# A graph network on one NeuronCore: one-hot rows made a group ahead, and the sums on TensorE split around the products

## The chip, the cores and the metric

One NeuronCore of a Trainium2 chip runs the whole program. The metric is the device time of one execution in microseconds (us). The names used here: TensorE (PE in the profile) does the matrix products, VectorE (DVE) the elementwise work and reductions, ScalarE (ACT) the activations, GpSimd (POOL) issues the indirect DMAs, SyncE (SP) issues plain DMAs.

## The reference

Four graph layers run one after another over 100000 nodes with 16 features and up to 50000 edges, each with a residual connection and a layer norm ahead of it:

```python
edge_index = jnp.stack([src, dst])
h = relu(layernorm(x)); x = x + L0(h)   # messages x[src]*edge_weight*weight, summed by dst
h = relu(layernorm(x)); x = x + L1(h)   # 16 basis matrices per edge, from edge_attr_2, summed by src
h = relu(layernorm(x)); x = x + L2(h)   # two edge convolutions (edge_attr_8), forward and reversed, 8 columns each
h = relu(layernorm(x)); x = x + L3(h)   # tensor product with edge_attr_8, silu, summed by src, then a node update
```

In each layer every edge makes a message of 16 numbers, and the messages of one target node are added (a segment sum).

## The kernel before

The edges have been sorted into 128 partitions of 448 places. In each layer's edge loop the 448 places are taken in 56 **groups** of 8 (`G`), four groups to a turn of the loop (`RING`), 14 turns (`ROUNDS`). In what follows k is the group in hand. The engines run as separate programs that meet only at semaphores; each goes through its own instructions in the order in which they are written. For one group:

- SyncE fetches the edges' records (`rec`), three groups ahead or more. GpSimd gathers the rows of the source nodes with 8 indirect DMAs (`gather`, L464).
- TensorE transposes the gathered rows (L589, into `psT`), and ScalarE copies the result to SBUF as `featT` (`features`, L769; L766 in layer 2). `bandT` and `bandS` are the semaphores of these two steps. Layer 0 has neither.
- TensorE multiplies `featT` by the layer's weights (`product`, L562): four products in layers 1 and 2, two in layer 3. They go by turns into the two halves of `psP`, so product m waits until VectorE has used product m-2 (semaphore `used`). In layer 2 `root_products` (L578) follow.
- VectorE multiplies each product by the edge's coefficients (L1147 in layer 1, L1160 in layer 2, L1175 in layer 3), reduces (L1152, L1168, L1180), and spreads the message over a one-hot of 14 columns (`spread_out`, L1104, 128x1792). In layer 3 ScalarE puts a silu (L791) between the reduction (semaphore `preact`) and the spread, and VectorE does `run` of the group before while it waits for that.
- ScalarE makes the **one-hot rows** of the group, 8 matrices of 128x128 in `at_lo` (`partition_of`): eight activations at L749 and one over 128x1024 at L753. `at_lo` has two buffers, one for even and one for odd groups, so this waits (semaphore `summed`) until TensorE has done all the sums of the group two before the one that it is made for.
- TensorE multiplies one-hot row and spread message (`sums`, L553, 8 of them, 128x224, in two halves of 4) **for the group before**, into `psK`, after the products of the group in hand.
- VectorE adds each of these sums to a running total (`run`, L1122, 8 instructions), again for the group before, and SyncE stores the totals to HBM (L366).

In the trace every fp32 matmul leaves two records, so "L562 x4" is two products and "L553 x16" is eight sums.

## Time and profile before

| | |
|---|---|
| median of three executions | 5087.49 us (5068.58 to 5103.22) |
| profiled execution | 5089.95 us, its span 5088.2 us |
| VectorE busy | 2884.8 us, 57% |
| TensorE busy | 2165.9 us, 43% |
| ScalarE busy | 1187.9 us, 23% |
| edge loops (first to last spread) | layer 0 645 to 1509 us, layer 1 2031 to 2839, layer 2 3025 to 3794, layer 3 3936 to 4655 |

No engine is busy for much more than half of the span. The program is a chain of stages with different limits, so the shares say little, and the edge loops have to be read one by one: how long one group takes, which engine waits in it, and for what. The time between the loops (norms, the sort at the start, the node update at the end) is not touched by the change.

### The profile page before, as it was taken

Reading aid. Unit: us, or ns where it says so; the run is one execution under the profiler, and the core shown is the slowest. Engines: PE = TensorE matmul, PEld = TensorE weight load, DVE = VectorE, ACT = ScalarE, POOL = GpSimd, SP = SyncE. Lnnn points to the kernel's source line nnn. Section 1 sums busy time; section 2 is a strip of 40 time slices with the busy share of each in tenths; the row PEclk is TensorE's granted clock in tenths of the full one; section 3 lists DMA queues with packets and bytes.
Section 4 is the critical chain, followed back from the end, with each engine's and each line's share of the span. In section 5 each row is a group of like instructions: output and inputs, shape, how many; then the busy total and the mean of one; then the engine's idle time right before and its main releaser. Section 6 shows DMA issues by size and latency. Waiting matters only on the chain.

```text
span 5088.2 us, 36295 instructions
## 1 busy us (share of the span) xinstructions
PE 2165.9 (43%) x6770; PEld 1435.3 (28%) x6770; DVE 2884.8 (57%) x4329; ACT 1187.9 (23%) x2942; POOL 2833.8 (56%) x2799
## 2 busy tenths in 40 slices
PE   1210023434210000566666216666650465455998
PEld 0000022323200000333333105555540343333444
DVE  8205734445310016577777766767766566565897
ACT  0000112223111002233333223343431233232111
POOL 4777765555677761555555025555521565553786
PEclk7555566666655555788888657777775777777999
DMA  5000122222400002122223212222233222224110
GB/s 151 8 9 7 60 55 76 84 76 83 60 27 23 14 13 83 51 73 73 73 73 73 84 59 76 77 79 81 78 79 101 67 89 78 78 77 80 30 35 22
DMA packets 200402, 319.82 MB, mean 63 GB/s; under 512 B 83898, under 2 KB 166698, under 8 KB 199971
## 3 DMA queue, kind: packets, MB, share of 16 engines
q1 hardware_dynamic: 112848, 265.61, 14.8%
q0 software_dynamic: 82368, 21.64, 6.7%
q10 hardware_dynamic: 5140, 32.09, 1.6%
q14 instruction: 34, 0.28, 0.0%
q8 instruction: 12, 0.20, 0.0%
HBM read 66.90 MB, written 252.21 MB: 63 GB/s over the span
## 4 chain that ended last, share of the span: by engine, by line
issue 26%; PE 21%; DVE 20%; another core or an unknown queue 10%; SPq 5%; DVEq 2%; POOL 1%; ACT 1%; DMA 1%; POOLq 0%; ACTq 0%
DVE work L1122 10%; PE psX L562 7%; PE psX L651 6%; PE psK L553 6%; SPq L407 2%; SPq L408 2%; SPq L406 1%; DVEq L1122 1%; DVE natD L1147 1%; DVE work L1104 1%; DVE psX L1152 1%; PE psX L578 1%; POOL rows L464 1%; ACT work L749 1%
## 5 line engine op out<-in xcount | busy, mean ns | idle before, releaser
L464 POOL DMA_INDIRECT rows<-table,rec x1792 | 1696.9, 947 | 1775.7 <-issue 555.3
L1122 DVE SCALAR_TENSOR_TENSOR work<-work,keep,psK 128x224 f32<-128x224 f32 x1792 | 800.1, 446 | 951.0 <-remote 622.6
L553 PE MATMUL psK<-work 128*128 128x224 f32 x3584 | 952.7, 429 | 813.8 <-DVE work L1122 489.8
L553 PEld LDWEIGHTS psK<-work 128*128 128x128 f32 x3584 | 843.0, 241 | 1005.5 <-DVE work L1122 501.4
L562 PE MATMUL psX<-natD 128*128 128x512 f32 (+1 forms) x1120 | 671.0, 738 | 821.5 <-DVE natD L1147 197.8
L749 ACT ACTIVATE work<-iota,rec 128x128 f32<-128x128 f32 x1792 | 546.0, 391 | 702.1 <-remote 364.5
L562 PEld LDWEIGHTS psX<-natD 128*128 128x128 f32 x1120 | 255.4, 253 | 1094.3 <-issue 565.8
L446 POOL DMA_INDIRECT edges_by_dst<-natD,pos x391 | 441.5, 1129 | 184.8 <-issue 126.9
L446 POOL DMA_INDIRECT edges_by_src<-natS,pos x391 | 397.4, 1016 | 127.0 <-issue 127.0
L1104 DVE TENSOR_TENSOR work<-at_hi,psX 128x1792 f32<-128x1792 f32 x224 | 452.4, 2019 | 14.3 <-issue 8.4
L651 PE MATMUL psX<-natD,work 128*128 128x512 f32 x784 | 342.1, 596 | 1.0 <-ACT work L827 1.0
L497 POOL TENSOR_TENSOR work<-natS 128x512 f32<-128x512 f32 x196 | 244.8, 1264 | 145.0 <-DVE natS L1257 144.6
L589 PE MATMUL psX<-ident,rows 128*128 128x128 f32 x168 | 47.0, 280 | 604.7 <-DMA rows<-table,rec 604.7
L1257 DVE TENSOR_TENSOR natS<-psX,h 128x1024 f32<-128x1024 f32 x196 | 238.4, 1216 | 63.0 <-PE psX L651 63.0
L753 ACT ACTIVATE work<-work,one 128x1024 f32<-128x1024 f32 x224 | 257.2, 1148 | 8.0 <-ACT work L749 0.8
L769 ACT ACTIVATE natD<-psX 128x128 f32<-128x128 f32 x112 | 31.1, 277 | 849.1 <-PE psX L589 389.6
L1147 DVE TENSOR_TENSOR natD<-psX,natD 128x512 f32<-128x512 f32 x224 | 150.0, 689 | 125.5 <-PE psX L562 105.3
L682 ACT ACTIVATE work<-h 128x1792 f32<-128x1792 f32 x28 | 47.5, 1697 | 656.1 <-issue 523.8
L589 PEld LDWEIGHTS psX<-ident,rows 128*128 128x128 f32 x168 | 24.4, 145 | 609.4 <-issue 465.4
L1019 DVE SCALAR_TENSOR_TENSOR work<-h,slw,work 128x1792 f32<-128x1792 f32 x7 | 14.6, 2084 | 318.1 <-DMA work<-scan 318.1
L651 PEld LDWEIGHTS psX<-natD,work 128*128 128x128 f32 x784 | 138.0, 190 | 191.7 <-issue 105.7
L1160 DVE TENSOR_TENSOR natD<-psX,rec 128x288 f32<-128x288 f32 x224 | 97.5, 454 | 145.4 <-PE psX L562 98.8
(142 smaller groups left out, 2058.7 us busy)
## 6 DMA issues: line engine op xcount, KB each, us to landing
scan<-work SPq DMA_DIRECT2D x224, 896.0 KB
rows<-table,rec POOLq DMA_INDIRECT x1792
table<-h ACTq DMA_DIRECT2D x28, 896.0 KB, 3.8
work<-scan SPq DMA_DIRECT2D x168, 112.0 KB, 2.0
rec<-edges_by_dst SPq DMA_DIRECT2D x112, 84.0 KB
natD<-scan SPq DMA_DIRECT2D x56, 112.0 KB, 2.0
edges_by_dst<-natD,pos POOLq DMA_INDIRECT x391
edges_by_src<-natS,pos POOLq DMA_INDIRECT x391
```

The lines of the kernel that those rows point to most:

```text
L446: pool.indirect_dma_start(out=rec_by[s].ap(), out_offset=bass.IndirectOffsetOnAxis(ap=pos[s][0:n, u:u + 1], axis=0), in_=nat[0:n, u * F:(u ...
L464: pool.indirect_dma_start(out=rows[k][:, u * D:(u + 1) * D], out_offset=None, in_=table.ap(), in_offset=bass.IndirectOffsetOnAxis(ap=rec[k ...
L497: nc.gpsimd.tensor_tensor(hf, w[:, :, :, 0:8], w[:, :, :, 8:16], ALU.add).then_inc(up["half"], 1)
L553: nc.tensor.matmul(psK[:, o:o + BW], at_lo[par][:, t * P:(t + 1) * P], spread[par][:, t * BW:(t + 1) * BW], start=True, stop=True)\
L562: nc.tensor.matmul(psP[m % 2][:, 0:w.shape[1]], featT[:, s * P:(s + 1) * P], w, start=True, stop=True).then_inc(e["prod"], 1)
L651: k = nc.tensor.matmul(psQ[q % 2][:, j * 512:(j + 1) * 512], rt[:, b * P:(b + 1) * P], W4[:, m * 512:(m + 1) * 512], start=True, stop=True)
L749: a = S.activation(at_lo[par][:, t * P:(t + 1) * P], iota1[:, :], ACT.Abs, bias=field(l, k, LO[ORDER[l]])[:, t, :])
L753: S.activation(at_lo[par], at_lo[par], ACT.Relu, scale=-1.0, bias=one[:, :]).then_inc(e["lo"], 1)
L1104: V.tensor_tensor(spread[par].rearrange("p (u c f) -> p u c f", c=BC, f=D), v3(at_hi[par][:, :], BC)[:, :, :, None].to_broadcast([P, G, BC ...
L1122: V.scalar_tensor_tensor(acc[par][:, t * BW:(t + 1) * BW], was, keep[s][:, bass.ds(q * G + t, 1)], psK[:, o:o + BW], ALU.mult, ALU.add).th ...
L1147: V.tensor_tensor(prod[:, m * 512:(m + 1) * 512].rearrange("p (u o k) -> p u o k", o=D, k=D), psP[m % 2].rearrange("p (u o k) -> p u o k", ...
L1257: V.tensor_tensor(products(q)[0], psQ[q % 2].rearrange("p (u k i) -> p u k i", k=D, i=D), v3(h[:, bass.ds(c * CW + 64 * q, 64)])[:, :, Non ...
```

## The change

On TensorE the products of a group are cut in two: products 0 and 1, then the first four sums of the group before, then the remaining products (and the root products of layer 2), then the other four sums. On ScalarE `partition_of` is called for the next group instead of the one in hand, and in layer 3 after the silu instead of ahead of it. The buffers stay as they are: two of `at_lo`.

```diff
@@ TensorE, group(i, k)
                         pe.wait_ge(e["bandS"], g + 1)
-                        for m in range(n):
+                        for m in range(2):
                             product(i, k, m, first)
-                        if l == 2:
-                            root_products(i, k, first)
                     if not first:
                         sums(i, k, 0, second)
+                    for m in range(2, n):
+                        product(i, k, m, first)
+                    if l == 2:
+                        root_products(i, k, first)
+                    if not first:
                         sums(i, k, 1, second)
@@ ScalarE
                 def partition_of(i, k, started):
                     par = k % 2
+                    act.wait_ge(rec_in[k], i * 16 + (PAST_REC[l] + 16))
                     if started:
                         act.wait_ge(e["summed"], i * (RING * G) + (k - 1) * G)
...
-                def group(i, k, started=True):
+                def group(i, k, started=True, last_one=False):
                     if l == 2 and k == 0:
                         root_rows(i, k)
                     if l:
                         features(i, k)
-                    act.wait_ge(rec_in[k], i * 16 + (PAST_REC[l] + 16))
                     if l == 1:
                         hat_factors(i, k)
-                    partition_of(i, k, started)
                     if l == 3:
                         act.wait_ge(e["preact"], i * RING + (k + 1))
                         S.activation(raw[k % 2], basis, ACT.Silu, scale=NORM_MSG).then_inc(e["silu"], 1)
-
+                    if last_one:
+                        return
+                    if k + 1 < RING:
+                        partition_of(i, k + 1, started)
+                    else:
+                        partition_of(i + 1, 0, True)
+
+                partition_of(0, 0, False)
                 for k in range(RING):
-                    group(0, k, k >= 2)
-                with act.Fori(1, ROUNDS) as i:
+                    group(0, k, k >= 1)
+                with act.Fori(1, ROUNDS - 1) as i:
                     for k in range(RING):
                         group(i, k)
+                for k in range(RING):
+                    group(ROUNDS - 1, k, last_one=k == RING - 1)
```

On TensorE, in the loop of layer 1, one group reads like this before (L550 and L561 are the instructions that compute what the next one waits for):

```order
L589 MATMUL psX<-ident,rows 128x128 [waits gath1]
L591 REGISTER_ALU
L561 ISA [waits e1_bandS]
L562 MATMUL psX<-natD 128x512 [waits e1_used] x2
L561 REGISTER_ALU
L562 MATMUL psX<-natD 128x512 [waits e1_used]
L561 REGISTER_ALU
L562 MATMUL psX<-natD 128x512 [waits e1_used]
L550 ISA [waits e1_lo,e1_spread]
L553 MATMUL psK<-work 128x224 [waits e1_run]
L553 MATMUL psK<-work 128x224 x3
L553 MATMUL psK<-work 128x224 [waits e1_run]
```

and like this in the changed kernel:

```order
L589 MATMUL psX<-ident,rows 128x128 [waits gath1]
L591 REGISTER_ALU
L561 ISA [waits e1_bandS]
L562 MATMUL psX<-natD 128x512 [waits e1_used] x2
L550 ISA [waits e1_lo,e1_spread]
L553 MATMUL psK<-work 128x224 [waits e1_run]
L553 MATMUL psK<-work 128x224 x3
L561 REGISTER_ALU
L562 MATMUL psX<-natD 128x512 [waits e1_used]
L561 REGISTER_ALU
L562 MATMUL psX<-natD 128x512 [waits e1_used]
L553 MATMUL psK<-work 128x224 [waits e1_run]
```

The third and fourth product moved behind the first four sums; the last four sums still close the group.

On ScalarE, in the loop of layer 1, between two copies of `featT`, before (at group k, `e1_summed` stands for the sums of group k-2):

```order
L769 ACTIVATE natD<-psX 128x128 [waits e1_bandT]
L736 ACTIVATE hats<-rec,hatb 128x16 [waits rec2]
L736 ACTIVATE hats<-rec,hatb 128x16 x3
L740 ACTIVATE hats<-hats,one 128x64 [waits e1_hatsraw]
L747 REGISTER_ALU
L749 ACTIVATE work<-iota,rec 128x128 [waits e1_summed]
L749 ACTIVATE work<-iota,rec 128x128 x7
L753 ACTIVATE work<-work,one 128x1024 [waits e1_abs]
```

and in the changed kernel (here `e1_summed` stands for the sums of group k-1):

```order
L773 ACTIVATE natD<-psX 128x128 [waits e1_bandT]
L739 ACTIVATE hats<-rec,hatb 128x16 x4
L743 ACTIVATE hats<-hats,one 128x64 [waits e1_hatsraw]
L751 REGISTER_ALU [waits rec2]
L753 ACTIVATE work<-iota,rec 128x128 [waits e1_summed]
L753 ACTIVATE work<-iota,rec 128x128 x7
L756 REGISTER_ALU
L757 ACTIVATE work<-work,one 128x1024 [waits e1_abs]
```

The instructions are the same; what moved is the group that the one-hot rows belong to, and with it the sums that the `e1_summed` wait names.

On ScalarE in layer 3, before, the one-hot rows stand between the copy and the silu:

```order
L769 ACTIVATE natD<-psX 128x128 [waits e3_bandT]
L747 REGISTER_ALU [waits rec2]
L749 ACTIVATE work<-iota,rec 128x128 [waits e3_summed]
L749 ACTIVATE work<-iota,rec 128x128 x7
L753 ACTIVATE work<-work,one 128x1024 [waits e3_abs]
L791 ACTIVATE psX<-natD 128x128 [waits e3_preact]
```

and in the changed kernel they follow the silu (L794), ahead of the next copy:

```order
L773 ACTIVATE natD<-psX 128x128 [waits e3_bandT]
L794 ACTIVATE psX<-natD 128x128 [waits e3_preact]
L751 REGISTER_ALU [waits rec2]
L753 ACTIVATE work<-iota,rec 128x128 [waits e3_summed]
L753 ACTIVATE work<-iota,rec 128x128 x7
L756 REGISTER_ALU
L757 ACTIVATE work<-work,one 128x1024 [waits e3_abs]
L773 ACTIVATE natD<-psX 128x128 [waits e3_bandT]
```

The nine activations changed places with the silu, and the copy of the next group comes right behind them in both kernels' ScalarE program.

## Rows read from the trace of the kernel before

**Rows 1.** Busy time by edge loop, layers 1 to 3: PE, PEld, DVE, ACT, POOL, clock, DMA

```profile
2030.00:2845.00 815.00, 503.89 (x1380) 305.33 (x1381) 601.00 (x881) 270.60 (x825) 408.70 (x433) 0.81 0.26 69
3024.00:3800.00 776.00, 496.32 (x1860) 404.89 (x1860) 524.70 (x994) 297.48 (x769) 406.69 (x430) 0.74 0.27 74
3935.00:4660.00 725.00, 387.38 (x1163) 264.03 (x1164) 449.08 (x717) 222.25 (x606) 410.98 (x435) 0.77 0.29 78
```

**Rows 2.** The spread (L1104) of layers 1, 2, 3: min/median/max ns, first and last start

```profile
L1104 DVE TENSOR_TENSOR work<-at_hi,psX x56: 2020/2020/2022, 2030.6 to 2839.4; 128x1792 f32<-128x1792 f32 x56
...
L1104 DVE TENSOR_TENSOR work<-at_hi,psX x56: 2020/2021/2022, 3024.8 to 3793.5; 128x1792 f32<-128x1792 f32 x56
...
L1104 DVE TENSOR_TENSOR work<-at_hi,psX x56: 2014/2015/2022, 3935.7 to 4655.0; 128x1792 f32<-128x1792 f32 x56
```

**Rows 3.** Timeline of one group of layer 1: start us, us, what, [idle before <-releaser]

```profile
2145.74 0.28 ACT L769 ACTIVATE natD<-psX 128x128 f32<-128x128 f32 x1 [9.56 <-remote]
...
2147.12 2.43 ACT L749 ACTIVATE work<-iota,rec 128x128 f32<-128x128 f32 x8
...
2149.58 1.15 ACT L753 ACTIVATE work<-work,one 128x1024 f32<-128x1024 f32 x1
...
2151.59 3.52 PE L562 MATMUL psX<-natD 128*128 128x512 f32 x4 [3.46 <-DVE natD L1147]
...
2157.98 0.27 PE L589 MATMUL psX<-ident,rows 128*128 128x128 f32 x1
...
2160.00 0.28 ACT L769 ACTIVATE natD<-psX 128x128 f32<-128x128 f32 x1 [9.28 <-remote]
...
2160.41 2.68 PE L562 MATMUL psX<-natD 128*128 128x512 f32 x4 [2.16 <-ACT natD L769]
```

**Rows 4.** PE alone in three windows: busy us (records), granted clock, DMA share, GB/s

```profile
2131.60:2133.60 2.00, 1.98 (x4) 1.00 0.15 27
...
2152.00:2155.00 3.00, 3.00 (x5) 0.55 0.62 216
...
882.00:885.20 3.20, 3.14 (x8) 0.54 0.00 0
```

**Rows 5.** Eight sums in a row, layer 1

```profile
2154.95 3.19 PE L553 MATMUL psK<-work 128*128 128x224 f32 x16
```

**Rows 6.** Who waits in layer 1 on DVE: us in total, times, longest

```profile
DVE natD L1147 <- PE psX L562: 104.3, 98, 1.6
```

**Rows 7.** Timeline of one group of layer 2

```profile
3157.49 0.81 ACT L766 ACTIVATE natD<-psX,shift,gain 128x128 f32<-128x128 f32 x2 [7.02 <-PE psX L589]
...
3158.42 1.23 PE L562 MATMUL psX<-natD 128*128 128x288 f32 x4 [1.15 <-ACT natD L766]
...
3162.30 2.29 PE L562 MATMUL psX<-natD 128*128 128x288 f32 x4 [2.65 <-DVE natD L1160]
...
3164.38 1.91 PE L578 MATMUL psX<-natD 128*128 128x128 f32 x8
...
3170.99 0.81 ACT L766 ACTIVATE natD<-psX,shift,gain 128x128 f32<-128x128 f32 x2 [7.97 <-PE psX L589]
```

**Rows 8.** Timeline of two groups of layer 3

```profile
4117.30 0.28 ACT L769 ACTIVATE natD<-psX 128x128 f32<-128x128 f32 x1 [0.88 <-issue]
...
4120.63 2.02 DVE L1104 TENSOR_TENSOR work<-at_hi,psX 128x1792 f32<-128x1792 f32 x1
...
4122.77 4.96 PE L553 MATMUL psK<-work 128*128 128x224 f32 x16 [3.08 <-issue]
...
4127.52 0.33 PE L589 MATMUL psX<-ident,rows 128*128 128x128 f32 x1
...
4131.46 0.28 ACT L769 ACTIVATE natD<-psX 128x128 f32<-128x128 f32 x1 [5.87 <-issue]
...
4131.87 3.77 PE L562 MATMUL psX<-natD 128*128 128x512 f32 x4 [4.02 <-issue]
...
4140.23 0.28 ACT L769 ACTIVATE natD<-psX 128x128 f32<-128x128 f32 x1
```

## The prediction, made before the changed kernel ran

> **What bounds the kernel now.** I read the stages first [rows 1]: the change touches only the edge loops, and in none of them is an engine busy throughout. In layer 1 VectorE has 601 of 815 us, in layers 2 and 3 some two thirds. So the limit of each loop is a ring of waits, and its price is the time of one group. First and last of 56 spreads [rows 2] give 14.7 us a group in layer 1, 14.0 in layer 2 and 13.1 in layer 3, start-up and odd stalls included; in the steady stretches it is 14.3 in layer 1 (copy to copy, 2145.74 to 2160.00) [rows 3], 13.5 in layer 2 [rows 7], and 11.5 in layer 3 (22.93 us for two groups, 4117.30 to 4140.23) [rows 8].
>
> Layer 1 is set by VectorE with a little help from TensorE: its only regular wait is for products 2 and 3, 104.3 us in 98 waits [rows 6], about 1.9 us a group. Without it VectorE would need about 14.3 - 1.9 = 12.4 us. The one-hot rows are no one's wait today: they are ready at 2149.58 + 1.15 = 2150.73, and the sums that read them come a group later [rows 3].
>
> What matters for the change is the slack in the ring TensorE-ScalarE, which now hardly exists: ScalarE copies `featT` as soon as the transpose is there, and the first product starts 0.41 us after the copy's start (2160.00 to 2160.41) [rows 3]. Before that copy ScalarE was idle for 9.28 us, so its own work of 3.6 us on the one-hot rows hides completely.
>
> **Layer 0.** It has no products and no copy; both engines do the same there in the same order. Cost 0, from both sides.
>
> **The split of the sums, taken alone.** TensorE is idle for 3.46 us ahead of product 2 [rows 3], since product 2 needs `used` from VectorE. Four sums cost 1.6 us at the higher clock (half of 3.19) [rows 5] and 3.1 us at the lower, with 0.54 of full speed granted (882.00 to 885.20) [rows 4]. They are allowed to run there: their spread is done in the group before, and the bank they write is free after the first half of the preceding `run`. So the four sums go into an idle stretch, and four sums fewer stand between product 3 and the next transpose. Alone, this is worth between 0 and the whole wait of 1.9 us a group in layers 1 and 2, if TensorE comes to product 2 at the higher clock: products 2 and 3 took 3.52 us there [rows 3], at a granted clock of 0.55, against 1.98 us for two products at 1.00 [rows 4]. (1.00 is 2.4 GHz, 0.5 is 1.2 GHz; TensorE changes between these two.) In layer 3 there are only two products; the order there does not change.
>
> **The one-hot rows a group ahead.** Nine activations move, none is added. But `at_lo` has two buffers. Rows made for group k+1 go where those of k-1 lie, so they wait for the last sum of k-1, and that is TensorE's last work in group k. Behind this wait on ScalarE's queue stands the copy of group k+1, behind the copy the products of k+1, and behind these the last sums of k. Before, the same wait named sums that were a group old. So a ring closes that was open: last sum, 3.6 us of one-hot rows (2147.12 to 2150.73) [rows 3], copy, products, sums. TensorE can do nothing but one transpose during the 3.6 us and the copy.
>
> The Trainium skill, page "TensorE: Matmul & The Clock Gate", section "Architectural detail: the array is 16× 32×32, not 1× 128×128", says that ScalarE works its queue strictly in order. The rows agree in that no copy passes the activations ahead of it; were it otherwise, this step would cost nothing.
>
> Ring in **layer 1**, from rows: one-hot rows 3.6, copy to first product 0.41, products 0 and 1, four sums, products 2 and 3, four sums. At the higher clock 3.6 + 0.4 + 1.98 + 1.6 + 1.98 + 1.6 = 11.2 us; at the lower one 3.6 + 0.4 + 3.52 + 3.1 + 3.52 + 3.1 = 17.2. Between these ends lies the 14.3 of today. The granted clock in this loop is 0.81 of full on average [rows 1], and products 2 and 3 run slowly after 3.46 idle us [rows 3, 4]. The new ring has one idle stretch of 4.0 us a group, so I take the first products slow (3.52), the sums behind them in between (2.4) and the rest fast: 3.6 + 0.4 + 3.5 + 2.4 + 2.0 + 1.6 = 13.5. To this comes that the transpose recorded at 2157.98 with 0.27 us was not seen by ScalarE before 2160.00 [rows 3]: there TensorE finished 1.7 us later than recorded. This was hidden behind VectorE and is now in the ring; I take half of it, 0.8, since one group shows only that it occurs: 14.3. Change **0** (bounds: 12.4, VectorE's own, to 17.2, each times 55).
>
> The Trainium skill, page "TensorE: Matmul & The Clock Gate", section "HAM oscillation", says that waits between bursts of products throttle the clock again, so that each burst starts slowly. This trace shows it with the 3.52 us behind the 3.46 idle ones; by the rule the ring would never be the fast one of 11.2 us.
>
> Ring in **layer 2**: 3.6 + 0.93 (copy to product) + 2.29 (two products, slow) + 2.4 + 1.23 (fast) + 1.0 to 1.9 (root products, 1.91 slow and half of it fast) + 1.6 = 13.1 to 14.0 [rows 5, 7], against 13.5. The middle of it with a small part of the same late finish is 13.8, +0.3 us, times 55 = **+16 us**. All fast gives 3.6 + 0.93 + 1.23 + 1.6 + 1.23 + 1.0 + 1.6 = 11.2, all slow 3.6 + 0.93 + 2.29 + 3.1 + 2.29 + 1.91 + 3.1 = 17.2.
>
> **Layer 3** is where it costs. Today the copy comes at once after the sums, the products run while VectorE does `run` and the spread, and the sums start when the spread ends (4120.63 + 2.02, sums at 4122.77) [rows 8]. The silu gains nothing from standing ahead of the one-hot rows, since the reduction that it waits for ends after them. The new ring: 3.6 + 0.4 + 1.98 to 3.77 (two products) + 3.2 to 5.0 (eight sums) [rows 4, 5, 8] = 9.2 to 12.8; with slow products and sums in between (4.3) 12.1 us. Every second group moreover has a stall that I can't explain: the transpose is recorded at 4127.52, the copy starts at 4131.46, 3.6 us late [rows 8]. Today's 11.5 us has this in it once in two groups (1.8 a group). If it stays whole in the ring, 12.1 + 1.8 = 13.9, +2.4 us a group; if it falls into slack, 12.1, +0.6. I take the middle, +1.5, times 55 = **+82 us**.
>
> **The sum**: 5089.95 + 0 + 16 + 82 = 5188 on the profiled execution, which is 2.5 us above the median of the runs. Predicted: **5185 us**, 1.9% above.
>
> **Rivals.**
>
> A. The products come in time and the clock is up: the forecast turns to **faster**. The place is products 2 and 3 in layers 1 and 2. With the sums between, TensorE works without a break from the first product to the last sum, and by product 2 it has the higher clock. VectorE then loses its wait of 1.9 us, and the ring at 12.4 to 13 is below today's group. It decides from where the ring falls under 14.3 in layer 1 and 13.5 in layer 2. Price: -1.3 times 55 in layer 1 = -72, -1.0 times 55 = -55 in layer 2, with +30 in layer 3, makes 4990. For it speaks the 3.19 us of eight sums behind slow products [rows 5]; against it the late finish at 2157.98, and that 4.0 idle us come ahead of each burst.
>
> B. It cancels: layers 1 and 2 gain 0.5 us a group each (-55) and layer 3 loses 0.8 (+44); or the stalls of layer 3 take up its longer ring. 5080, within 1%.
>
> C. The ring runs at the lower clock more than I take, 1 us more in each of the three layers: +165 over the forecast at the most, 5350; half of it 5265.
>
> D. The change doesn't do what it says: `at_lo` for k+1 is not made during the products of k at all, since it waits for the sums behind them. That is part of the forecast, not a case of its own; if the ring were hidden behind VectorE everywhere (12.4 us of it in layer 1), the time would not move: 5087, and it counts with B.
>
> **Chances.** Forecast (5130 to 5240) 0.45, A 0.25, B and D 0.20, C 0.10. The three runs of before spread by 0.7%, so about 1% is what can be told from no change. Faster by over 1% (below 5037): 0.25. Within 1%: 0.20. Slower by over 1% (above 5138): 0.55. The range leaves out the fast end of A and the slow end of C: 5000 to 5270. The forecast's own is 5130 to 5240.
>
> **What the profile would show.** Right: ahead of the one-hot rows (L753 in the changed kernel) ScalarE is idle for several us with TensorE's sums (L553) as releaser, and the copy (L773) follows the one-hot rows without a gap; TensorE's wait ahead of products 0 and 1 is named after the copy or ScalarE and is near 4 us; layer 3 takes over 13.5 us a group, layers 1 and 2 stay within 0.5 of today's. Rival A: VectorE's wait for products (104.3 us) mostly gone in layer 1, and the granted clock of the loop above 0.81. Wrong in the size: the stalls of layer 3, whose cause the trace doesn't name, may grow or vanish when the order shifts; and the late finish of layers 1 and 2 may have been tied to VectorE's spread, which no longer runs beside the last sums.

## The result, and the profile after

| | before | changed |
|---|---|---|
| median (14 runs of each, same chip) | 5088.32 us (5065.86 to 5113.18) | 5116.11 us (5103.53 to 5132.0) |
| changed / before | | **1.0057**, 95% interval 1.0039 to 1.0075 |
| profiled execution, its span | 5089.95, 5088.2 us | 5116.13, 5114.4 us |
| granted clock over the span | 0.694 | 0.681 |

The change costs 28 us, 0.6%. The forecast was 98 us, 1.9%, with 5130 to 5240 us as its own range: 5116 lies below that, within the 1% that had a chance of 0.20. To see where the 28 us lie, follow the first and last spread of each loop (L1116 in the changed kernel answers to L1104, [rows 2]); layers 1, 2, 3:

```profile
L1116 DVE TENSOR_TENSOR work<-at_hi,psX x56: 2020/2021/2023, 2027.2 to 2799.3; 128x1792 f32<-128x1792 f32 x56
...
L1116 DVE TENSOR_TENSOR work<-at_hi,psX x56: 2020/2020/2022, 2981.9 to 3807.1; 128x1792 f32<-128x1792 f32 x56
...
L1116 DVE TENSOR_TENSOR work<-at_hi,psX x56: 2011/2014/2020, 3949.9 to 4680.7; 128x1792 f32<-128x1792 f32 x56
```

Against [rows 2] the changed kernel is 3.4 us ahead when layer 1 begins, 40.1 ahead at its end (2799.3 against 2839.4), 13.6 behind at the end of layer 2, 25.7 at the end of layer 3, 26.2 at the end of the span. So layer 1 **gained** 36.6 us (808.7 to 772.1), layer 2 **lost** 56.4 (768.7 to 825.1), and layer 3 lost 11.5 (719.3 to 730.8). The forecast had 0, +16, +82. A caution for all such sums: layer 0, where no order changed, took 757 to 869 us in the profiles of this study, while the first spread of layer 1 starts between 2002 and 2033 us in all of them. Some 15 us either way is noise of one profile; the medians decide on the whole, the loops only on the place. The 11.5 us of layer 3 are within that noise.

Busy time by loop, as in [rows 1] (PE, PEld, DVE, ACT, POOL, granted clock, DMA share, GB/s), of the changed kernel:

```profile
2030.00:2845.00 815.00, 539.98 (x1389) 345.05 (x1387) 614.91 (x899) 268.69 (x812) 404.62 (x429) 0.73 0.27 73
3010.00:3850.00 840.00, 474.49 (x1833) 396.34 (x1833) 535.25 (x999) 295.47 (x756) 386.18 (x410) 0.74 0.26 73
3990.00:4735.00 745.00, 404.06 (x1202) 268.75 (x1201) 463.24 (x724) 215.96 (x586) 394.79 (x416) 0.76 0.28 78
```

In layer 1 the clock fell from 0.81 to 0.73 while the loop became shorter. (This window reaches some 45 us past the end of the changed loop; over the loop alone, 2027 to 2800 us, the clock is 0.74.) A slower TensorE and a faster loop is no contradiction: the gain didn't come from its speed.

**The ring has closed as the prediction said.** What ScalarE waits for (engine line waited for: us in total, times, longest us) in layer 1, 2030 to 2845 us:

```profile
ACT work L753 <- PE psK L553: 381.1, 44, 8.7
```

and in layer 2, 3000 to 3850 us ("remote" is a releaser that the profile can't name; by the timeline below it is the same sums, later than recorded):

```profile
ACT work L753 <- remote: 320.2, 31, 31.4
...
ACT work L753 <- PE psK L553: 177.2, 22, 9.0
```

ScalarE's wait stood ahead of the copy before [rows 3]; now it stands ahead of the one-hot rows, with TensorE's sums as releaser, and the copy follows without a gap. One group of layer 1, the answer to [rows 3]:

```profile
2159.56 0.26 ACT L773 ACTIVATE natD<-psX 128x128 f32<-128x128 f32 x1
...
2159.95 3.78 PE L562 MATMUL psX<-natD 128*128 128x512 f32 x4 [3.85 <-issue]
...
2163.52 2.89 PE L553 MATMUL psK<-work 128*128 128x224 f32 x8
...
2166.24 1.88 PE L562 MATMUL psX<-natD 128*128 128x512 f32 x4
...
2167.96 1.68 PE L553 MATMUL psK<-work 128*128 128x224 f32 x8
...
2169.67 2.44 ACT L753 ACTIVATE work<-iota,rec 128x128 f32<-128x128 f32 x8 [8.66 <-PE psK L553]
...
2172.15 1.15 ACT L757 ACTIVATE work<-work,one 128x1024 f32<-128x1024 f32 x1
...
2173.20 0.26 ACT L773 ACTIVATE natD<-psX 128x128 f32<-128x128 f32 x1
```

Read it round the ring, from start to start: one-hot rows to copy 3.53 us (2169.67 to 2173.20), copy to products 0.39, products 0 and 1 to the sums 3.57, four sums to products 2 and 3 2.72, those to the last four sums 1.72, these to the next one-hot rows 1.71 (2167.96 to 2169.67). That is 13.64 us, and the last sums, recorded from 2167.96 to 2169.64, let ScalarE go at once. The late finish that the prediction put into this ring (0.8 us) isn't there. Nor is it in the others: counted over the trace, the one-hot rows of layer 1 start 0.04 us after the recorded end of the last sum in the median, and over 0.5 us after it in 2 of 54 groups. VectorE's wait for products, the answer to [rows 6], for 2030 to 2815 us:

```profile
DVE natD L1159 <- PE psX L562: 78.6, 80, 2.1
```

One group of layer 2, the answer to [rows 7]:

```profile
3189.98 2.44 ACT L753 ACTIVATE work<-iota,rec 128x128 f32<-128x128 f32 x8 [8.78 <-remote]
...
3193.51 0.79 ACT L770 ACTIVATE natD<-psX,shift,gain 128x128 f32<-128x128 f32 x2
...
3194.43 2.28 PE L562 MATMUL psX<-natD 128*128 128x288 f32 x4 [6.38 <-ACT natD L770]
...
3196.50 3.19 PE L553 MATMUL psK<-work 128*128 128x224 f32 x8
...
3199.49 1.49 PE L562 MATMUL psX<-natD 128*128 128x288 f32 x4
...
3200.53 0.94 DVE L1172 TENSOR_TENSOR natD<-psX,rec 128x288 f32<-128x288 f32 x2 [3.33 <-PE psX L562]
...
3201.71 1.68 PE L553 MATMUL psK<-work 128*128 128x224 f32 x8
...
3205.02 2.44 ACT L753 ACTIVATE work<-iota,rec 128x128 f32<-128x128 f32 x8 [9.62 <-remote]
```

This ring takes 15.04 us. Two of its terms are larger than forecast: the four sums took 3.19 us, all at the lower clock, where I had put 2.4; and the last sums end at 3203.39 by the record, while the one-hot rows start at 3205.02, 1.63 us later. The groups of this loop differ much more than those of layer 1 (most take 11.4 to 18.3 us), but the late finish is not of this group alone: its median over 54 groups is 1.70 us, and it is over 0.5 us in 39. VectorE idles 3.33 us for product 2, which now stands behind the slow sums.

Two groups of layer 3, the answer to [rows 8]:

```profile
4124.53 2.45 ACT L753 ACTIVATE work<-iota,rec 128x128 f32<-128x128 f32 x8 [1.22 <-PE psK L553]
...
4128.06 0.26 ACT L773 ACTIVATE natD<-psX 128x128 f32<-128x128 f32 x1
...
4128.45 3.64 PE L562 MATMUL psX<-natD 128*128 128x512 f32 x4 [3.85 <-issue]
...
4131.88 3.27 PE L553 MATMUL psK<-work 128*128 128x224 f32 x16
...
4135.19 2.44 ACT L753 ACTIVATE work<-iota,rec 128x128 f32<-128x128 f32 x8 [0.80 <-PE psK L553]
```

The ring is 10.66 us (4124.53 to 4135.19): 3.53 + 0.39 + 3.43 + 3.31. The eight sums ran in 3.27 us, at the higher clock, where the forecast took 4.3. And the unexplained stalls, which it carried along, shrank. What VectorE's `run` waits for in layer 3, before (3935 to 4660 us):

```profile
DVE work L1122 <- remote: 156.8, 28, 18.4
```

and in the changed kernel (3990 to 4735 us):

```profile
DVE work L1134 <- remote: 93.9, 17, 9.3
```

One of these stalls in the changed kernel, with GpSimd's last gather of a row of them:

```profile
4101.57 3.19 PE L553 MATMUL psK<-work 128*128 128x224 f32 x16
...
4111.41 0.94 POOL L464 DMA_INDIRECT rows<-table,rec  x1 [0.30 <-issue]
...
4113.33 2.44 ACT L753 ACTIVATE work<-iota,rec 128x128 f32<-128x128 f32 x8 [9.29 <-remote]
4113.43 2.19 DVE L1134 SCALAR_TENSOR_TENSOR work<-work,keep,psK 128x224 f32<-128x224 f32 x4 [7.54 <-remote]
```

By the record TensorE is done with the sums at 4104.76. ScalarE and VectorE, which both wait for them, go on 8.6 us later, within 0.10 us of each other. In between GpSimd issues gather after gather (eight from 4102.68 on, about one every 1.25 us), and both waits end 1.0 us after the last of these has ended at 4112.35. That both were let go together says that the sums' completion reached them late; the recorded end of TensorE's work isn't what its waiters see. The trace's record of the semaphore `summed` agrees: it has updates at 4102.13, 4103.42, 4108.41, 4110.52 and 4113.30 (five of the eight are on record), while the sums that make them are recorded as ended from 4102.12 to 4104.76. Whether the sum itself or only its signal was late, the trace doesn't tell. The Trainium skill, page "Perfetto Trace Analysis", section "Tensor Engine Instruction (MATMUL, LD_WEIGHTS)", says that this end is estimated from the instruction's size, not observed; the stall agrees with that, though the page has no cause for a gap of this size.

### The profile page after: what moved, and what is told of

It is laid out like the page before. It is cut to its first block, busy times and chain, and to the rows that moved or that the text cites. A ratio compares the mean times of both kernels' runs of the same rounds, so it can differ in the third digit from the quotient of the medians.

```text
span 5114.4 us, 36362 instructions
## 1 busy us (share of the span) xinstructions
PE 2184.7 (43%) x6770; PEld 1467.6 (29%) x6770; DVE 2896.4 (57%) x4329; ACT 1189.8 (23%) x2942; POOL 2827.8 (55%) x2799
## 4 chain that ended last, share of the span: by engine, by line
PE 29%; issue 21%; another core or an unknown queue 15%; DVE 8%; ACT 6%; SPq 5%; POOL 2%; DVEq 1%; DMA 1%; ACTq 0%; POOLq 0%
PE psX L562 11%; PE psK L553 10%; PE psX L654 6%; ACT work L753 3%; DVE work L1134 3%; SPq L407 2%; SPq L408 2%; SPq L406 1%; POOL rows L464 1%; ACT natD L770 1%; ACT work L757 1%; DVEq L1134 1%; DVE work L1116 1%; ACT natD L778 1%
## 5 line engine op out<-in xcount | busy, mean ns | idle before, releaser
L553 PE MATMUL psK<-work 128*128 128x224 f32 x3584 | 1002.3, 441 | 705.9 <-DVE work L1134 464.4
L553 PEld LDWEIGHTS psK<-work 128*128 128x128 f32 x3584 | 883.0, 251 | 946.3 <-DVE work L1134 494.0
L562 PE MATMUL psX<-natD 128*128 128x512 f32 (+1 forms) x1120 | 712.5, 779 | 849.3 <-issue 364.1
L562 PEld LDWEIGHTS psX<-natD 128*128 128x128 f32 x1120 | 285.7, 273 | 1065.9 <-issue 974.1
L1116 DVE TENSOR_TENSOR work<-at_hi,psX 128x1792 f32<-128x1792 f32 x224 | 452.3, 2019 | 19.2 <-issue 13.4
L1187 DVE TENSOR_TENSOR natD<-psX,rec 128x512 f32<-128x512 f32 x112 | 77.5, 692 | 117.4 <-PE psX L562 86.3
```

The costliest lines, as they stand in the source:

```text
L553: nc.tensor.matmul(psK[:, o:o + BW], at_lo[par][:, t * P:(t + 1) * P], spread[par][:, t * BW:(t + 1) * BW], start=True, stop=True)\
L562: nc.tensor.matmul(psP[m % 2][:, 0:w.shape[1]], featT[:, s * P:(s + 1) * P], w, start=True, stop=True).then_inc(e["prod"], 1)
L1116: V.tensor_tensor(spread[par].rearrange("p (u c f) -> p u c f", c=BC, f=D), v3(at_hi[par][:, :], BC)[:, :, :, None].to_broadcast([P, G, BC ...
```

## The experiments

The table has each kernel's ratio to the kernel before on the same chip (whose median was 5081 to 5123 us on the chips used), and the lengths of the four loops in its profiled execution (first to last spread, as above). GpSimd's gathers of `rows` are halved or narrowed in 8 to 11, 13 and 14, so those runs compute other values. Where the text says "ring" it means the one-hot rows made a group ahead into two buffers, and "split" TensorE's new order.

| kernel | median us | ratio (95%) | L0 | L1 | L2 | L3 |
|---|---|---|---|---|---|---|
| before | 5088.3 | 1 | 863.1 | 808.7 | 768.7 | 719.3 |
| changed | 5116.1 | 1.0057 (1.0039 to 1.0075) | 837.4 | 772.1 | 825.1 | 730.8 |
| 1 split alone | 5054.9 | 0.9951 (0.9934 to 0.9969) | 757.4 | 766.1 | 771.9 | 721.4 |
| 2 ring alone | 5133.4 | 1.0101 (1.0082 to 1.0119) | 866.0 | 800.9 | 805.3 | 734.5 |
| 3 both, four buffers | 5098.5 | 1.0028 (1.0003 to 1.0054) | 855.9 | 773.4 | 765.5 | 765.7 |
| 4 both, root rows first | 5119.4 | 1.0068 (1.0046 to 1.0090) | 869.0 | 779.2 | 806.7 | 738.1 |
| 5 before, one signal | 5108.0 | 1.0010 (0.9983 to 1.0036) | 853.3 | 797.6 | 770.2 | 737.7 |
| 6 both, one signal | 5145.6 | 1.0096 (1.0061 to 1.0132) | 867.8 | 774.5 | 826.6 | 743.6 |
| 7 split, one signal | 5101.8 | 1.0006 (0.9980 to 1.0032) | 838.6 | 776.4 | 802.6 | 751.2 |
| 8 before, half the gathers in layer 3 | 4905.4 | 0.9631 (0.9581 to 0.9680) | 759.3 | 798.6 | 769.6 | 563.6 |
| 9 before, half in layers 1 to 3 | 4839.3 | 0.9464 (0.9420 to 0.9508) | 784.3 | 789.6 | 714.2 | 564.5 |
| 10 both, half | 4860.9 | 0.9506 (0.9462 to 0.9551) | 766.4 | 747.4 | 746.8 | 602.8 |
| 11 split, half | 4732.3 | 0.9251 (0.9207 to 0.9294) | 784.0 | 752.7 | 657.4 | 565.4 |
| 12 both, longer ring in layer 1 | 5150.9 | 1.0065 (1.0040 to 1.0091) | 789.0 | 772.2 | 830.8 | 762.4 |
| 13 before, narrow gathers | 5160.7 | 1.0122 (1.0086 to 1.0159) | 795.3 | 806.0 | 783.1 | 789.4 |
| 14 ring, half | 4872.6 | 0.9546 (0.9511 to 0.9582) | 863.4 | 747.5 | 745.4 | 602.7 |

### 1. The split alone

```diff
-                        for m in range(n):
+                        for m in range(2):
                             product(i, k, m, first)
-                        if l == 2:
-                            root_products(i, k, first)
                     if not first:
                         sums(i, k, 0, second)
+                    for m in range(2, n):
+                        product(i, k, m, first)
+                    if l == 2:
+                        root_products(i, k, first)
+                    if not first:
                         sums(i, k, 1, second)
```

> Only TensorE's part: the first four sums between products 1 and 2; ScalarE makes the one-hot rows of the group in hand, as before. Theory 1, the closed ring (the one-hot rows of k+1 wait for the last sums of k-1, and the copy of k+1 stands behind them): without the ahead part the ring stays open, four sums go into TensorE's idle stretch, VectorE's wait for products 2 and 3 shrinks; layer 1 at 12.8 to 13.3 us a group (before 14.2), layer 2 at 12.8 to 13.2 (before 13.6), layer 3 as before at 12.6: 4980 to 5010 us. Theory 2, the rival (the split itself delays products 2 and 3 for VectorE, the ahead part is what gave layer 1 its gain): layer 1 at 14.2 to 15, 5090 to 5140 us.

Measured: 0.9951 (0.9934 to 0.9969), faster by 26 us, where the expectation had 80 to 110. Busy time of its layer 1 (columns as in [rows 1]):

```profile
2000.00:2790.00 790.00, 519.59 (x1393) 311.53 (x1393) 609.39 (x898) 270.62 (x825) 407.51 (x432) 0.81 0.26 74
```

and its spreads of layers 1 and 2:

```profile
L1107 DVE TENSOR_TENSOR work<-at_hi,psX x56: 2020/2020/2022, 2001.7 to 2767.8; 128x1792 f32<-128x1792 f32 x56
...
L1107 DVE TENSOR_TENSOR work<-at_hi,psX x56: 2020/2020/2022, 2956.0 to 3727.9; 128x1792 f32<-128x1792 f32 x56
```

With full gathers the split alone gives the whole gain of layer 1 (-42.6 us here, -36.6 in the changed kernel), with the clock at 0.81 as before: the slower clock of the changed kernel belongs to the ring. This profile is of the fastest of its eight runs, 28 us under their median, and its layer 1 starts 29 us earlier than before's, so the loops are read for the place and the median for the size. Layer 2 doesn't gain (+3.2), and the late finish grows there: the copy of `featT` starts 3.28 us after the recorded end of the transpose in the median, against 1.05 in the kernel before. Layer 3 doesn't move (+2.1), as it must, since its order is the same.

### 2. The one-hot rows a group ahead, alone

ScalarE's part of the change with TensorE's old order.

```diff
-                        for m in range(2):
+                        for m in range(n):
                             product(i, k, m, first)
+                        if l == 2:
+                            root_products(i, k, first)
                     if not first:
                         sums(i, k, 0, second)
-                    for m in range(2, n):
-                        product(i, k, m, first)
...
                         sums(i, k, 1, second)
```

> Only ScalarE's part: one-hot rows a group ahead, TensorE's order as before. Theory 1: the ring is closed just the same and has the same work in it, and VectorE now also waits for products 2 and 3 with no sums beside it; layer 1 at 13.7 to 14.5, layer 2 at 14.5 to 15, layer 3 as in the changed kernel (13.0): 5115 to 5170 us. Theory 2: layer 1 at 13.6 or below, total under 5090 us.

Measured: 1.0101 (1.0082 to 1.0119), the slowest of the four combinations. Spreads of layer 2:

```profile
L1113 DVE TENSOR_TENSOR work<-at_hi,psX x56: 2020/2020/2022, 3018.3 to 3823.6; 128x1792 f32<-128x1792 f32 x56
```

805.3 us, +36.6; layer 3 +15.2, layer 1 -7.8. So the two halves have opposite signs: the split gives 0.5%, the one-hot rows ahead cost 1.0%, and together they cost 0.6%. The product of the two ratios is 1.0051, within the interval of the whole.

### 3. The ring opened: four buffers of one-hot rows

Both parts of the change, with two more buffers in layers 1 to 3, so that the one-hot rows wait for sums that are two groups older.

```diff
+        at_lo4 = at_lo + [natS[:, 2048:3072], natS[:, 3072:4096]]
...
+                    rows_of = at_lo4[(k - 1) % RING] if l else at_lo[par]
...
-                        act.wait_ge(e["summed"], i * (RING * G) + (k - 1) * G)
+                        act.wait_ge(e["summed"], i * (RING * G) + (k - (3 if l else 1)) * G)
...
-                        a = S.activation(at_lo[par][:, t * P:(t + 1) * P], iota1[:, :], ACT.Abs,
+                        a = S.activation(to[:, t * P:(t + 1) * P], iota1[:, :], ACT.Abs,
```

> The whole change, with four buffers of one-hot rows in layers 1 to 3 instead of two, so that the rows of group k+1 wait for sums three groups old. Theory 1: the ring is open again and the result is that of the split alone, 4980 to 5010 us, with ScalarE's wait for the sums gone. Theory 2 (the order on ScalarE itself costs, the copy standing behind 3.6 us of one-hot rows, whatever they wait for): 5100 to 5120 us as in the changed kernel.

Measured: 1.0028 (1.0003 to 1.0054). What ScalarE waits for in layer 2 of this kernel (L772 is the copy):

```profile
ACT natD L772 <- remote: 399.2, 44, 22.1
```

and its spreads of layer 2:

```profile
L1118 DVE TENSOR_TENSOR work<-at_hi,psX x56: 2020/2020/2022, 2982.8 to 3748.3; 128x1792 f32<-128x1792 f32 x56
```

The wait is back at the copy, and layer 2 at 765.5 us (before: 768.7; changed: 825.1). Nothing else was changed but the buffers, so the 56 us of layer 2 go with the closed ring. Layer 1 stays at 773.4: its gain needs no closed ring and isn't hurt by one. The whole misses: the expectation was the result of the split alone, 4980 to 5010 us, and the median is 5098.5, 44 us above that kernel (5054.9). In the profiles this lies in layer 3: 765.7, 44 us above the split alone and 35 above the changed kernel, with the ring open. Since the medians of the whole differ by as much, it isn't the noise of one profile. What goes with it are the stalls (experiments 8 and 13): `run`'s waits without a named releaser are 218.5 us here, 146.5 with the split alone and 93.9 in the changed kernel. Why they grow with four buffers isn't shown.

### 4. The root rows ahead of the one-hot rows

In layer 2 ScalarE copies the root rows (`root_rows`, L761) at the start of every fourth group. In the changed kernel that stands behind the one-hot rows, and TensorE waits for it. Here it is put ahead of them.

```diff
-                    if l == 2 and k == 0:
-                        root_rows(i, k)
...
                     else:
+                        if l == 2:
+                            root_rows(i + 1, 0)
                         partition_of(i + 1, 0, True)
...
+                if l == 2:
+                    root_rows(0, 0)
```

> The whole change, but in layer 2 ScalarE makes the root rows of the next turn's first group ahead of the one-hot rows instead of behind them. In the changed kernel TensorE waits for that copy 10 times, 52.2 us in all. Theory 1 (the one-hot rows stand in a ring, and everything queued behind them lengthens it): 13 groups get 1.4 to 4 us back, 5116 - 20 to - 50 = 5066 to 5096 us. Rival (that wait is hidden by VectorE anyway): 5110 to 5120 us.

Measured: 1.0068 (1.0046 to 1.0090), against 1.0057 for the changed kernel. Layer 2 is 806.7 in its profile, 18 us less, but layers 1 and 3 are 7 us longer each and the median of the whole is no shorter. The expected 20 to 50 us didn't come, so at most a part of layer 2's loss lies there.

### 5, 6, 7. One signal for four sums

Every sum raises `summed` by one. If the stalls came from many signals in a row, one signal of four would shorten them. The edit was laid on the kernel before (5), the changed kernel (6) and the split alone (7).

```diff
-                        nc.tensor.matmul(psK[:, o:o + BW], at_lo[par][:, t * P:(t + 1) * P],
-                                         spread[par][:, t * BW:(t + 1) * BW], start=True, stop=True)\
-                            .then_inc(e["summed"], 1)
+                        kk = nc.tensor.matmul(psK[:, o:o + BW], at_lo[par][:, t * P:(t + 1) * P],
+                                              spread[par][:, t * BW:(t + 1) * BW], start=True, stop=True)
+                    kk.then_inc(e["summed"], 4)
```

> The kernel before with one change: of each four sums only the last one signals (by 4) instead of each by 1; all waits are at multiples of 4, so nobody waits for less. It is about the stalls that the trace doesn't explain: in layer 0 VectorE waits 15.73 us at 879.82 for sums that TensorE has on record at 860.87 to 864.2, and the signals of these four come about 4.9 us apart; in layer 3 they come 2.1 us apart. Theory S (the signals of TensorE's sums are delivered slowly there, one by one): a quarter of the signals takes most of the stalls away, layer 0 falls from 860 to under 760 us and layer 3 from 719 to under 660: 4850 to 4950 us. Rival (the recorded sums are in truth done late, for a reason that has nothing to do with the signals): within 1% of before, 5060 to 5110 us.

> The changed kernel with the same edit of the signals. Theory S, and the closed ring: without the stalls nothing in layer 3 takes up the longer ring any more, so that layer 3 is now 1 to 2 us a group above that of the kernel before with the same edit, 55 to 110 us, and the whole 1.5 to 3% above it: 4950 to 5060 us. Rival: as the changed kernel, 5090 to 5130 us, layer 3 within 20 us of before's.

> Only TensorE's part of the change, with the same edit of the signals. If theory S holds, both gains add: 25 to 50 us below the kernel before with the same edit, 4800 to 4920 us. Rival: 5030 to 5060 us, as the split alone.

Measured: 1.0010 (0.9983 to 1.0036), 1.0096 (1.0061 to 1.0132) and 1.0006 (0.9980 to 1.0032). Fewer signals bring nothing to the kernel before and cost the other two some 0.4 and 0.6% against 1.0057 and 0.9951, more than either of the times expected for them (at most 5130 and 5060 us): why, isn't shown. No waiter can have lost a signal that it needed earlier: VectorE waits at every fourth sum and ScalarE at every eighth, with one signal or four. In layer 3 of experiment 5 `run`'s waits without a named releaser are 149.2 us, against 156.8. The theory that the number of signals makes the stalls falls.

### 8. Half the gathers in layer 3

On the kernel before. The second half of each group's rows isn't gathered, and older rows stand in its place; all other work stays. TensorE's wait for the gathers is lowered to match.

```diff
-                    for u in range(G):
+                    for u in range(G if l < 3 else G // 2):
                         pool.indirect_dma_start(
...
-                        pe.wait_ge(gath[k], i * GATHERED + (PAST_GATHERED[l] + GATHERED))
+                        pe.wait_ge(gath[k], i * (GATHERED if l < 3 else GATHERED // 2) + (PAST_GATHERED[l] + (GATHERED if l < 3 else GATHERED // 2)))
```

> The kernel before, but in layer 3 GpSimd gathers 4 of each group's 8 rows; the other rows keep what an earlier layer left there, so the values of layer 3 are not the reference's. GpSimd then has 5 us of issues a group instead of 10. If the stalls of layer 3 come with GpSimd's gathers, VectorE's waits for sums there (156.8 us) fall under 60 us and the loop from 719 to under 660 us: 5020 us. If they have nothing to do with them, the loop stays at 700 to 720 us: 5070 to 5100 us.

Measured: 0.9631 (0.9581 to 0.9680). Spreads of layer 3:

```profile
L1104 DVE TENSOR_TENSOR work<-at_hi,psX x56: 2012/2014/2020, 3897.4 to 4461.1; 128x1792 f32<-128x1792 f32 x56
```

and `run`'s waits there (3890 to 4480 us):

```profile
DVE work L1122 <- PE psK L553: 56.6, 52, 3.4
...
DVE work L1122 <- remote: 6.6, 1, 6.6
```

Layer 3 falls from 719.3 to 563.6 us, and of the waits without a named releaser (28 with 156.8 us before) one of 6.6 us is left; the 56.6 us are regular short ones of 1.1 us. So the stalls go with GpSimd's gathers. No engine's own work became shorter except GpSimd's, which had been busy for 411 of 725 us [rows 1].

### 9, 10, 11 and 14. The four combinations with half the gathers in layers 1 to 3

With the stalls mostly out of the way, the parts of the change can be read loop by loop. 9 is the kernel before, 10 the changed one, 11 the split alone, 14 the ring alone, each with

```diff
-                    for u in range(G):
+                    for u in range(G // 2 if l else G):
                         pool.indirect_dma_start(
...
```

and the waits for the gathers lowered to match.

> The kernel before, with 4 gathers of 8 in each group of layers 1 to 3 (the other rows of a group keep older data, so the values of these layers are not the reference's). It is the base for the next two. From the half gathers in layer 3 alone: layer 3 at 10.2 us a group, 564 us; layers 1 and 2 as before or a little faster (14.1 and 13.4): 4880 to 4910 us.

> The changed kernel with the same half gathers. Theory G (the closed ring costs what the rows say, and in layer 3 the stalls that come with the gathers took its place): without the stalls layer 3 is at 12.0 us a group, 95 to 105 us above the base; layer 2 at 13.8 to 14.2, 20 to 40 us above it; layer 1 at 13.65, 20 to 25 below it; in all 90 to 120 us above the base. Rival (the ring costs layer 3 little at any time, 0.4 us a group): layer 3 within 30 us of the base, in all 20 to 60 us above it.

> TensorE's part alone with the same half gathers. Theory G: the ring is open, layer 3 equals the base (564 us), layer 1 is 20 to 30 us below it, layer 2 at 13.0 to 13.4: 20 to 50 us below the base. Rival (the split delays products 2 and 3 in layer 2): layer 2 above the base by 10 us or more.

> ScalarE's part of the change alone, with 4 gathers of 8 in layers 1 to 3 (values as in the other runs with half gathers). If the ring closed by the one-hot rows a group ahead is the whole cost, layer 3 is at 603 us as with both parts, layer 2 at 745 to 775, layer 1 at 750 to 790 (the base 564, 714, 790): 4860 to 4920 us. Rival (it takes both parts to cost anything): layers 2 and 3 within 10 us of the base, 4830 to 4850.

Layer 3's spreads in 9:

```profile
L1104 DVE TENSOR_TENSOR work<-at_hi,psX x56: 2014/2014/2020, 3824.9 to 4389.3; 128x1792 f32<-128x1792 f32 x56
```

and in 10:

```profile
L1116 DVE TENSOR_TENSOR work<-at_hi,psX x56: 2011/2014/2020, 3820.8 to 4423.6; 128x1792 f32<-128x1792 f32 x56
```

The ring costs layer 3 38 us (564.5 to 602.8 and 602.7), 0.7 us a group. In layer 2 it costs 31 to 33 us (714.2 to 745.4 and 746.8). In layer 1 it costs nothing; the ring alone even gains 42 us there (789.6 to 747.5), as much as both parts together, so with half the gathers the gain of layer 1 doesn't need the split. In all three layers 10 and 14 agree within 1.4 us: once the ring is closed and the stalls are few, the ring sets the group, and the split adds nothing to it. Without the ring the split gives layer 1 37 us and layer 2 57 (11):

```profile
L1107 DVE TENSOR_TENSOR work<-at_hi,psX x56: 2020/2021/2022, 2945.4 to 3602.9; 128x1792 f32<-128x1792 f32 x56
```

with the granted clock of that loop at 0.92, against 0.77 in 9. This is what rival A described, in a kernel without the ring:

```profile
2946.00:3603.00 657.00, 426.39 (x1852) 341.60 (x1852) 517.47 (x983) 297.30 (x769) 197.25 (x209) 0.92 0.26 85
```

The late finish goes with the gathers too, like the stalls. In layer 2 its median is 1.05 us before (at the copy), 3.28 with the split alone (at the copy) and 1.70 in the changed kernel (at the one-hot rows); with half the gathers, in 9, 11 and 10, it is 0.04, and at most one of the 54 or 55 groups has over 0.5. So of the 56 us that layer 2 loses with full gathers, 31 to 33 are the ring's own work, and some 24 go with the late finish that the closed ring has in it, if the ring's own price is the same with full gathers.

Here the ring costs more than with full gathers, because there it had partly taken the place of stalls: with them, layer 3 loses 11.5 us by the ring, without them 38. On medians the ring alone is 0.9546 against 0.9464, intervals apart; the changed kernel 0.9506, where the intervals overlap, though each of its runs (4858.8 to 4863.7 us) is above each of 9's (4822.8 to 4841.9); the split alone 0.9251, 2.2% below 9. Three expectations missed: 10 had layer 3 at 95 to 105 us above its base and it was 38, its rival under 30; 9 had 4880 to 4910 us and came out at 4839, since layer 2 gained as well; 11 had a gain of 20 to 50 us and it was 107.

### 12. The ring of layer 1 made longer

One more activation ahead of the copy, of 0.29 us by itself, in layer 1 of the changed kernel.

```diff
+        spare = sb("spare", [P, P])
...
+                    if l == 1:
+                        S.activation(spare[:, :], iota1[:, :], ACT.Copy)
                     if l:
                         features(i, k)
```

> The changed kernel with one more activation of 128x128 on ScalarE in each group of layer 1, ahead of the copy, which lengthens the closed ring there by 0.3 us (0.39 us busy, 0.29 apart). Ring theory in its plain form: 13.65 becomes 13.95 us a group, layer 1 longer by 16 us. Rival (five kernels came out at 13.65 to 13.67 us a group in layer 1, with the ring open or closed; then the group takes this time because TensorE's clock rises and falls once in the same time, and there is slack in the ring): it stays at 13.65, layer 1 within 3 us of 772.

Measured: layer 1 took 772.2 us, against 772.1. Its timeline (L790 is the added activation, L774 the copy, L563 products, L554 sums):

```profile
2149.93 3.77 PE L563 MATMUL psX<-natD 128*128 128x512 f32 x4 [4.04 <-issue]
...
2153.50 2.70 PE L554 MATMUL psK<-work 128*128 128x224 f32 x8
...
2161.95 1.15 ACT L758 ACTIVATE work<-work,one 128x1024 f32<-128x1024 f32 x1
2163.01 0.29 ACT L790 ACTIVATE spare<-iota 128x128 f32<-128x128 f32 x1
2163.20 0.26 ACT L774 ACTIVATE natD<-psX 128x128 f32<-128x128 f32 x1
```

The idle stretch ahead of the products did grow, from 3.85 to 4.04 us. But the first four sums shrank by as much: 2.70 us in all 43 groups from 2100 to 2700 us, where the changed kernel has 2.90 in 38 of 44. The added idle time was paid out of time at the lower clock, and the group stayed at 13.65 us. The granted clock of the changed kernel at products 0 and 1, at the first four sums, and from there to the next one-hot rows, in the group shown above (PE, clock, DMA share, GB/s):

```profile
2159.90:2163.50 3.60, 3.55 (x4) 0.50 0.08 15
2163.50:2166.20 2.70, 2.70 (x9) 0.54 0.47 173
2166.20:2169.70 3.50, 3.50 (x15) 1.00 0.46 141
```

It is so in every group: from 2100 to 2700 us the granted clock rises 44 times in the changed kernel and 43 times in this one, each time 13.65 or 13.66 us after the last, and from one spread to the next it is 13.65 us as well (from 2171 us on; the groups ahead of that come to it step by step, 13.48, 13.57, 13.61, 13.63, 13.64). So the group takes exactly the time in which the clock falls and rises once, and the rival on record, that there is slack in this ring and the group doesn't grow, came true. That the clock's course holds the group at this length fits all of it, but it is argued: no run here changed the clock by itself. A term can't be added to this ring without looking at what it does to TensorE's clock behind it. With an open ring the groups aren't alike: with four buffers and with the split alone they alternate, mostly between 12.85 and 14.65 us, at a clock of 0.82. Their means over the same stretch are 13.65 and 13.66; why these agree with the closed ring's is not explained.

### 13. Gathers of half the rows

On the kernel before, eight gathers a group as ever, each of 64 rows instead of 128 in layers 1 to 3 (the other 64 rows aren't fetched).

```diff
-                            out=rows[k][:, u * D:(u + 1) * D], out_offset=None, in_=table.ap(),
+                            out=rows[k][0:(64 if l else P), u * D:(u + 1) * D], out_offset=None, in_=table.ap(),
                             in_offset=bass.IndirectOffsetOnAxis(
-                                ap=rec[k][:, u * F + f:u * F + f + 1].bitcast(i32), axis=0))\
+                                ap=rec[k][0:(64 if l else P), u * F + f:u * F + f + 1].bitcast(i32), axis=0))\
```

> The kernel before, with all 8 gathers a group in layers 1 to 3, each of 64 rows instead of 128 (partitions 64 to 127 keep older rows, so the values of these layers are not the reference's). If the number of GpSimd's issues holds up the sums, layer 3 stays at 700 to 740 us and the whole at 5060 to 5110. If it is the rows moved (or what GpSimd spends on each), layer 3 falls to 565 to 600 us and the whole to 4840 to 4920.

Measured: 1.0122 (1.0086 to 1.0159), and layer 3 took 789.4 us, 70 more than before and 50 above the longer of the two lengths expected. `run`'s waits there:

```profile
DVE work L1122 <- remote: 249.3, 26, 18.4
```

Half the rows in the same number of gathers leave the stalls in place, even longer (249.3 against 156.8 us); half the gathers with full rows take them away. One gather occupies GpSimd for 908 ns with 64 rows and 947 with 128 (means of layer 3), so its time hardly depends on the rows. What counts is how many are issued, not what they carry. How they follow each other seems to matter too. Counted in layer 3 of each trace, GpSimd issues 15 or more gathers in a row, with pauses under 0.6 us, 13 times before (156.8 us of these waits), 3 times in the changed kernel (93.9), 18 times with four buffers (218.5), 21 times here (249.3), and never with half the gathers (6.6). Experiment 12 doesn't fit (140.5 us with 4), and no run set the pauses by itself, so this is a lead and not a cause. Nor do these runs separate the number of gathers from the time that GpSimd spends on them.

## Why the prediction was wrong in its size

**The mechanism** held in its form: the wait moved to the one-hot rows, the copy follows them, TensorE idles near 4 us ahead of products 0 and 1 (3.85), and opening the ring with two more buffers takes layer 2's loss away (825.1 to 765.5). The whole is slower, as forecast, but by 28 us and not 98, and the loss is in another place: the forecast had it in layer 3, and it is in layer 2. Layer 3 was expected above 13.5 us a group; 730.8 / 55 = 13.3. The step that failed is the size of layer 3's term, +82 us against 11.5 measured. The errors of the other two layers, -36.6 and +40, cancel, which is luck, so that the error of the total is layer 3's.

**Layer 1, forecast 0, measured -36.6.** The sum of the terms was good, 13.5 against 13.64 by the rows. The term that failed here is "I take half of it, 0.8": the late finish of [rows 3] isn't in the ring of the changed kernel, where the one-hot rows start 0.03 us after the recorded end of the sums. One group in the trace of before had been read as a property of the stage: of all 55 copies there the median starts 0.48 us after the recorded end of the transpose, and 25 over 0.5 us after it. Rival A had the direction right, at half its price (-72), but not its reason: the clock didn't rise, it fell to 0.73, and VectorE's wait was only cut (78.6 us in 80 waits), not gone. That the split alone gives this gain with full gathers is shown by experiment 1; with half of them the ring alone gives it too (14). Why 13.65 is the length of the group is only argued (12).

**Layer 2, forecast +16, measured +56.4.** Two terms were too small. "The sums behind them in between (2.4)" were 3.0 (3196.50 to 3199.49), since they ran at the lower clock throughout, and "a small part of the same late finish" (about 0.3) was 1.63. Together +1.9; products 2 and 3 and the root products took 2.2 us, start to start, for the 2.7 put down, and some 0.2 more fell away elsewhere, which leaves 15.04 - 13.8 = 1.2 us. So the late finish was put where it didn't come, in layer 1, and left out where it came. Both came from one sample, [rows 3]; the same count over layer 2 of before gives a median of 1.05 us, over 0.5 in 41 of 55 groups, so the trace of before did show that it belongs to layer 2 more than to layer 1.

**Layer 3, forecast +82, measured +11.5.** This term made the error of the whole: "with slow products and sums in between (4.3) 12.1 us". The forecast is the ring's price without stalls, 12.1 - (11.5 - 1.8) = 2.4 us a group or 132 us, less half of a stall of 1.8 us, 50 us. Experiments 9, 10 and 14 give the first of these as 38 us, 0.7 a group: the ring is 10.66 us and not 12.1, since its sums ran at the higher clock (3.3 for 4.3) and its products and steps took 0.4 us less, and a group of before without stalls takes 564.5 / 55 = 10.3 and not 9.7. (In experiment 10, 43 of layer 3's 55 groups take 10.1 to 10.9 us, with a median of 10.67, and ten take 11.6 to 12.3; the mean is 10.96.) With full gathers 27 of the 38 us don't show in the loop, while VectorE's unnamed waits fell from 156.8 to 93.9 us, where the forecast had 50 of 132. So the step "if it falls into slack" was roughly right, and the ring was priced 94 us too high.

**What nothing in the trace of before decided** was the cause of the stalls. They go with the number of GpSimd's indirect DMAs (experiments 8 and 13), not with the rows in each (13) or with the number of signals (5), and the late finish of layers 1 and 2 goes with them as well (9 to 11). How an issue on GpSimd holds back the completion that TensorE's waiters see stays open.

**Rivals B, C and D.** B, the cancelling of a gain and a loss, is nearest to what happened (5116 against its 5080), with the loss in another layer than it said. C, a slower clock throughout, was right on layer 2's sums alone. D: the one-hot rows did wait for the sums, as it says, but the ring wasn't hidden. The split alone, at 0.9951, beats both kernels; with the one-hot rows made in their own group it keeps the gain of layer 1 and has no ring to pay for.

## What to carry to other kernels

Before an operation is moved ahead of its use, look at the buffer that it writes: with two buffers "a group ahead" means "behind the last reader", and the queue behind that wait comes along. Test the halves of a change by themselves, since a gain (the split's 26 us) can hide in a whole that loses (28 us). Count a wait over all groups of a loop before it is a term of a sum, not in one of them. And a stall without a named releaser may be carried over neither whole nor by half: find by one cut of the suspect (here half the gathers) what it hangs on.

## What the runs showed of the hardware that was not expected

- In one stall TensorE's sums were seen as done 8.6 us after their recorded end, by two engines at once, while GpSimd issued indirect DMAs about 1.25 us apart. With half as many of them layer 3 went from 719.3 to 563.6 us; with as many of half the rows it took 789.4. The smaller delays of layer 2 (a median of 1.70 us in the changed kernel) went to 0.04 us with half the gathers. A gather of 64 rows took GpSimd 908 ns, one of 128 rows 947.
- 0.2 us more of idle time ahead of TensorE's burst made the four sums in it 0.2 us shorter (2.90 to 2.70), at the same time per group, 13.65 us, which is also the time from one rise of the granted clock to the next.
- A loop went from 808.7 to 772.1 us while its granted clock fell from 0.81 to 0.73.
